# Reordering the projections on TensorE and the stage copies on ScalarE in a Mamba and attention kernel

## The edit

On PE, `rows(T + 1)` is issued ahead of the sum in slot 0 of step T, `dt_in(T + 1)` in slot 1 ahead of the sum in slot 2, and `mean(T + 2)` and `z(T + 1)` after that sum; the convolution goes ahead of the sum in the slots in which both stand, and two sums are one slot later. `dt_in` and `z` change places in the use of their PSUM banks, so their waits are changed too. On ACT, the copy of the rows is in slot 0 instead of 1, the absolute value of dt in slot 2 instead of 3, the copy of z in slot 4 instead of 1, the logarithm of the norm in slot 3 instead of 2, and the first `conv_exp` and `conv_log` are one slot later. No instruction is added or taken away.

```diff
@@ ScalarE, in the loop over s of step T @@
                     if s == 0 and head:
                         square(T + 2)
-                    if s == 1 and tail:
+                    if s == 0 and tail:
                         rows_copy(T + 1)
+                    if s == 1 and tail and (T + 1) % BATCH == 0:
+                        diagonal((T + 1) // BATCH)
+                    if s == 2 and tail:
+                        dt_abs(T + 1)
+                    if s == 3 and tail:
+                        dt_exp(T + 1)
+                    if s == 3 and head:
+                        norm_log(T + 2)
+                    if s == 4 and tail:
                         z_copy(T + 1)
-                    if s == 2 and tail and (T + 1) % BATCH == 0:
-                        diagonal((T + 1) // BATCH)
-                    if s == 2 and head:
-                        norm_log(T + 2)
-                    if s == 3 and tail:
-                        dt_abs(T + 1)
-                        dt_exp(T + 1)
...
                     if s in (7, 11) and head:
                         conv_relu(T + 2, s // 11)
+                    if s in (8, 11) and head:
                         conv_exp(T + 2, s // 11)
-                    if s in (8, 13) and head:
+                    if s in (9, 13) and head:
                         conv_log(T + 2, s // 13)
@@ TensorE: conv @@
-                    wait(pe, S["rl_ready"], n)
+                    if n > 1:
+                        pe.wait_ge(S["zc_ready"], n)
+                    else:
+                        wait(pe, S["rl_ready"], n)
@@ TensorE: z @@
-                wait(pe, S["u0_ready"], n)
+                wait(pe, S["rl_ready"], n + 1 if n else 0)
@@ TensorE: dt_in @@
-                pe.wait_ge(S["zc_ready"], n + 1)
+                wait(pe, S["u0_ready"], n)
@@ TensorE: out_proj_of @@
                 if live(T + 2):
-                    pe.wait_ge(S["rl_ready"], T + 3)
+                    pe.wait_ge(S["zc_ready"], T + 3)
@@ TensorE, in the loop over s of step T @@
+                    if s == 0 and tail:
+                        rows(T + 1)
                     if s in (0, 2) and T:
                         sum_y(T - 1, SPAIRS - 2 + s // 2)
+                    if s == 1 and tail:
+                        dt_in(T + 1)
+                    if s == 2 and head:
+                        mean(T + 2)
+                    if s == 2 and tail:
+                        z(T + 1)
                     if s == 4:
                         skip(T)
                     if s == 4 and T:
                         out_proj_of(T - 1)
-                    if s in (5, 6, 8, 10, 12, 14):
-                        sum_y(T, (5, 6, 8, 10, 12, 14).index(s))
-                    if s == 0 and tail:
-                        rows(T + 1)
-                        z(T + 1)
-                    if s == 1 and head:
-                        mean(T + 2)
-                    if s == 2 and tail:
-                        dt_in(T + 1)
                     if s in (6, 7, 10, 11) and head:
                         conv(T + 2, s // 10, (s % 2 if s < 10 else s - 10,))
+                    if s in (5, 7, 8, 11, 12, 14):
+                        sum_y(T, (5, 7, 8, 11, 12, 14).index(s))
```

## What the kernel has to compute

```python
xz = jnp.einsum('bsd,ed->bse', x, ip_w)                 # x is the RMS norm of the residual
xi, z = jnp.split(xz, 2, axis=-1)
xi = silu(causal depthwise conv over 4 tokens of xi)    # 256 channels
xdbl = jnp.einsum('bse,fe->bsf', xi, xp_w)              # "rows": 8 of dt, 16 of B, 16 of C
dt, Bm, Cm = jnp.split(xdbl, [DR_, DR_ + DS_], axis=-1)
dt = jax.nn.softplus(jnp.einsum('bsr,er->bse', dt, dtp_w) + dtp_b)
dA = jnp.exp(dt[..., None] * A)
dBu = dt[..., None] * Bm[:, :, None, :] * xi[..., None]
h = da * h + dbu;  y = einsum('bes,bs->be', h, c)       # scan over the tokens, 16 states
y = (y + xi * Dp) * silu(z)
return jnp.einsum('bse,de->bsd', y, op_w)               # added to the residual
```

## Baseline

| What | Value |
|---|---|
| Median of the timed runs | 937.3 us |
| Profiled execution, time and span | 934.37 us, 932.6 us |
| PE busy | 781.1 us (84%) |
| DVE busy | 756.4 us (81%) |
| ACT busy | 640.7 us (69%) |
| POOL busy | 583.7 us (63%) |
| DVE idle before L1236, until ACT L964 | 34.3 us, mostly (33.8 us) |
| POOL L1410, one | 2766 ns, x128 |
| POOL L1398, one | 1548 ns, x128 |

### One profiled run, no edit

The page is one execution under the profiler, slowest core; times in us unless marked ns, Lnnn a source line. Parts: engine busy times, 40 slices in busy tenths (PEclk is TensorE's granted clock), DMA queues, the critical chain, the costliest instruction groups (busy, mean ns, idle before and its releaser), DMA issues.

```text
span 932.6 us, 10834 instructions
## 1 busy us (share of the span) xinstructions
PE 781.1 (84%) x3124; PEld 503.9 (54%) x3124; DVE 756.4 (81%) x1111; ACT 640.7 (69%) x1408; POOL 583.7 (63%) x302
## 2 busy tenths in 40 slices
PE   5587887877988988889888677587899999989978
PEld 2254554544545545556455455355566665558943
DVE  1388999999899999999999999994887786847723
ACT  4586877878778777877787887663675566635423
POOL 2189999999999999999999889994000000014300
PEclk9689999998989889899899998989999999999989
DMA  3557442632525416335254164300000000000000
GB/s 110 227 204 236 174 171 94 226 136 97 184 79 230 171 57 214 137 110 184 67 207 170 65 225 171 102 1 0 1 1 1 0 0 1 1 1 1 1 0 23
DMA packets 16077, 95.11 MB, mean 102 GB/s; under 512 B 3188, under 2 KB 5592, under 8 KB 7832
## 3 DMA queue, kind: packets, MB, share of 16 engines
q1 hardware_dynamic: 16024, 94.48, 28.1%
HBM read 93.30 MB, written 1.18 MB: 101 GB/s over the span
## 4 chain that ended last, share of the span: by engine, by line
PE 34%; DVE 15%; issue 7%; ACT 4%; POOL 1%; DVEq 0%; ACTq 0%
DVE hs L1228 4%; PE psum L1505 4%; DVE psum L1246 3%; PE psum L723 3%; PE psum L300 3%; PE psum L694 3%; PE psum L716 3%; PE psum L705 3%; PE psum L294 2%; DVE hs L1236 2%; PE psum L867 1%; PE psum L809 1%; PE psum L799 1%; PE psum L789 1%; PE psum L1497 1%
## 5 line engine op out<-in xcount | busy, mean ns | idle before, releaser
L1505 PE MATMUL psum<-hc,ident 128*128 128x320 f32 (+1 forms) x1024 | 316.6, 459 | 80.9 <-POOL hc L1410 80.6
L1410 POOL TENSOR_TENSOR hc<-hs,bc 128x1280 f32<-128x1280 f32 (+1 forms) x128 | 354.1, 2766 | 46.2 <-DVE hs L1236 23.8
L1505 PEld LDWEIGHTS psum<-hc,ident 128*128 128x128 f32 x1024 | 204.0, 204 | 184.8 <-POOL hc L1410 115.6
L1236 DVE TENSOR_TENSOR_SCAN hs<-psum,drive 128x320 f32<-128x320 f32 x256 | 207.1, 809 | 34.3 <-ACT psum L964 33.8
L1398 POOL TENSOR_TENSOR drive<-uu,bc 128x640 f32<-128x640 f32 x128 | 198.1, 1548 | 23.4 <-DVE uu L1284 23.4
L1228 DVE TENSOR_TENSOR_SCAN hs<-drive,psum 128x640 f32<-128x640 f32 x128 | 187.8, 1467 | 0.1
L964 ACT ACTIVATE psum<-dt,nega 128x320 f32<-128x320 f32 x256 | 134.5, 525 | 51.7 <-DVE hs L1236 51.4
L974 ACT ACTIVATE drive<-dt,nega 128x319 f32<-128x319 f32 x256 | 127.9, 548 | 0.0
L408 POOL COPY dt<-hs 128x256 f32<-128x256 f32 (+1 forms) x8 | 3.1, 398 | 182.8 <-DVE hc L377 170.4
L1246 DVE TENSOR_TENSOR psum<-psum,bc 128x640 f32<-128x640 f32 x128 | 103.1, 805 | 0.1
L1456 PE MATMUL psum<-hn,wtap 128*128 128x320 f32 x256 | 81.2, 464 | 12.2 <-DVE xi L1262 8.2
(11 more groups left out here) (151 smaller groups left out, 1139.5 us busy)
## 6 DMA issues: line engine op xcount, KB each, us to landing
bc<-x_scratch SPq DMA_DIRECT2D x64, 1280.0 KB, 6.6
wtap<-w_taps SPq DMA_DIRECT2D x4, 512.0 KB, 6.9
win<-w_in SPq DMA_DIRECT2D x4, 256.0 KB, 6.1
wq<-w_q SPq DMA_DIRECT2D x2, 512.0 KB, 8.9
x_scratch<-xd SPq DMA_DIRECT2D x16, 40.0 KB, 1.5
h<-xT SPq DMA_DIRECT2D x1, 512.0 KB, 4.0
wout<-w_out SPq DMA_DIRECT2D x4, 128.0 KB, 5.9
wk<-w_k SPq DMA_DIRECT2D x1, 512.0 KB, 8.4
```

Source lines behind the costliest of these rows:

```text
L1236: V.tensor_tensor_scan(hs[:, 1, idx % OUTS, :], bank(DA1_BANK), dbu1[:, s % NBUF, :], 0.0, ALU.mult, ALU.add).then_inc(S["scan1_done"], 1)
L1410: pool.tensor_tensor(hc[:, :, slot_of(T, p), lo:], hs[:, :, slot_of(T, p), lo:], c_s, ALU.mult)\
L1505: i = mm(bank(Y_BANK + hf, lo), ident[:, :], hc[:, hf, slot_of(T, p).start + k, lo:], start=False, stop=p == SPAIRS - 1 and k == PAIR - 1)
```

## A guess before measuring

DVE sets the pace, with POOL limiting the gain: a step falls from 37.55 to 35.3 to 35.5 us, about 2.1 us less in each of 14 steps, 29 us. So 937.3 - 29 = 908 us, between 902 and 919 us.

## Timing with the edit

New time over old: 0.9957, so close to no change.

The changed kernel took 932.14 us (median of 11 runs, 928.9 to 937.77), the kernel before 937.21 us (935.2 to 938.12). The medians are 5.1 us apart. The ratio of the two is 0.9957, with an interval of 0.9942 to 0.9973, which is 4 us, give or take 1.5, where 29 were forecast. The profiled execution took 930.09 us (span 927.1 us). The code stands a few lines lower now: the half-1 scan is L1239, the gating product L1298, the sums L1511, the row projection L1477 and the dt projection L1493.

A forecast was written before the change was run, and what follows sets the result against it.

The forecast's parts named there:

- The row projection needs only data that are a step old, so it can run in PE's gap before the sum: On PE at the step's start: the row projection moves ahead of the sum, taking its 2.00 us wait from ACT's queue.
- PE's last sum, behind the dt projection, may also hold the gating product for up to 0.6 us: On PE at the step's end: the last sum, queued behind the dt projection, may delay DVE's gating product, up to 0.6 us.
- the 4.31 us: On PE: duration read for the second-to-last sum of the step before, after which the row projection came.
- The wait of 2.2 us for the decay goes: On DVE before one half-1 scan: the 2.18 us wait for a late ACT decay goes, about 2.1 us less a step.
- some 13 waits of 2.2 us: On DVE up to 640 us: 13 of 32 such waits, 33.8 us in all; the rest under half a microsecond.
- a gain in 14 steps: In the Mamba part: about 2.1 us less in each of 14 steps, 29 us in all.
- The small stalls should go too: On DVE: waits under half a microsecond go, as the first convolution exponential no longer stands ahead of a decay on ACT.
- What limits the gain is POOL: On POOL in the Mamba step: eight pairs of states cost some 34.8 us, level with DVE's 34.95 us without its waits.
- 34.8 us had been forecast as its least: On POOL: eight pairs of states cost 35.3 us, some 34.8 us as the two instructions of a pair overlap slightly.

## Afterwards

### Why the prediction was wrong

The forecast was 908 us, within 902 to 919 us; 932.1 us were measured. The direction was right and the size of the gain was not: 5 us of 29 by the medians, 4 us by the ratio.

The main cause: in most steps TensorE falls to half clock just where the new order has put VectorE's gating product (the product with the gate z) at the end of a chain on TensorE. The chain is the row projection, a sum over the states, the dt projection and the last sum. In a step with full clock throughout, the changed kernel needed 34.9 us. In its usual step the granted clock was 0.91, the sum behind the row projection took 3.7 to 3.9 us instead of 2.4 us, and the step took 37.6 us, as before the change. With three matmuls by a zero matrix put into each of two idle gaps of TensorE, and the order left as it is, the clock was 1.00 from 80 to 440 us, the steps took 34.9 us and the kernel 910.7 us. That is 21 us (932.1 - 910.7) that half clock held back. VectorE's waits on TensorE ahead of the gating product fell from 21.6 to 5.6 us, of which 4.6 us are one wait at the end that every version has, and its waits for decays fell from 9.5 to 3.7 us.

- **"The row projection needs only data that are a step old, so it can run in PE's gap before the sum": wrong, and this is the step that failed first.** The row projection of step T+1, issued at the start of step T, waits for the second half of `xi` (the output of the convolution stage) of the same T+1, and VectorE makes that only among its last instructions of step T-1, so it is just ahead and not a step old. In the trace after the change it started 0.06 us after `xi` was done, TensorE stood idle for 2.36 us before it, and the sum behind it, whose input had been ready for 2.0 us, had to wait for it. The semaphore count in the code (`xi_ready` of 2n + 2) said so, and so did the old trace: there `xi` ended at 306.04 us, after the sum had started at 305.87 us.
- **"PE's last sum, behind the dt projection, may also hold the gating product for up to 0.6 us": mis-sized, 1.6 to 2.0 us in eight of eleven steps.** The row projection and its wait now come first, so the chain is row projection, sum, dt projection, last sum (1.42 + 3.92 + 1.34 + 2.42 us, started at 334.48 and ended at 343.37 us, while the product could have started at 341.50 us). The price of the slow sum was not what made the term too small: the forecast read it as 4.31 us, half clock included. Started as soon as its input was there, even such a sum would have held the product for about 0.6 us (an estimate: from the start of the sum to the end of the chain it took 343.37 - 335.83 = 7.54 us, with 4.31 instead of 3.92 us for the sum 7.93 us; from 305.87 us that ends at 313.80 us, and the old trace's product could have started at 315.39 - 2.18 = 313.21 us). What was missing is that the sum starts 2.0 us after its input is there. But the forecast took the 4.31 us as fixed, where the same work takes 2.42 us at full clock. At full clock the chain is about 1.5 us shorter, and the product waited for 0 to 0.2 us even with the late start.
- **"The wait of 2.2 us for the decay goes": right, but counted too high.** The waits for decays fell from 33.8 to 9.5 us, and 17.0 us came back ahead of the gating product. The forecast took some 13 waits of 2.2 us and a gain in 14 steps. The old trace has 15 waits of 0.95 to 2.18 us, 27.4 us together, only three of them of 2.18 us, and none over 0.6 us after 502 us, in the last, shorter steps. With the product put one scan later the kernel took 927.0 us, since 1.1 us of waiting for a decay behind the dt projection was left: both ends of the chain are close to one another.
- **"The small stalls should go too": half right.** With half clock the second half of the convolution took 4.1 us instead of 2.4 us and two decays came 0.44 and 0.40 us late. In the steps with full clock these waits for decays were gone.
- **"What limits the gain is POOL" (GpSimd): right, and only visible at full clock.** With the gaps filled, GpSimd was busy for 120.0 of 120 us in three windows, and a step in which it also makes a layer's taps (2.4 us) took 37.1 instead of 34.9 us. 34.8 us had been forecast as its least.
- **The two parts of the change.** With the convolution part put back the kernel took 936.5 us, no different from before (0.9999, 0.9976 to 1.0022). So the measured 4 us seem to need the convolution part. With it the product did not wait for long in three of eleven steps; without it there was no such step. Why those three steps keep the clock up in the chain was not settled; one of them has the same gaps of 2.0 us (2.04 and 2.03 us). The start of the chain counts as well as the clock: with eight added matmuls in the first gap the clock was 1.00, but the row projection began 1.95 us after `xi` was there, the product waited 1.45 us in twelve steps, and the kernel took 937.6 us. An order with the row projection behind the sum again and the rest of the change kept was not run, so what the late start alone costs is open.

On the clock, the Trainium skill, page "TensorE: Matmul & The Clock Gate", Part 1, says that "the default state is throttled, and activity releases the throttle". By that rule, work without any use should keep the clock up, and the runs agree: with zeros times data in the gaps the granted clock was 1.00 from 80 to 440 us (from 80 to 520 us with more of them), where it had been 0.96, 0.96 and 0.91 over the same three windows without them.

### What to carry to other kernels

Before a wait is priced from a trace, compare the duration of the matmuls in it with the same matmuls elsewhere: where they differ by nearly two, part of the wait is the clock. Here a new order that left TensorE idle ahead of its critical chain kept that part. When work is moved to the front of an in-order queue, look up which instruction makes its last input and when; if that is only just ahead, all that stands behind the moved work waits as well. In this kernel idle gaps of 2 us ahead of the chain that bounds the step were worth filling with matmuls that add zero, but only with as much as the gap holds: 1.8 us in each gap gave 910.7 us, and 4.5 us in the first of them gave 937.6 us.

### What the runs showed of the hardware

In the changed kernel half clock came after gaps of TensorE of only 2.0 to 2.4 us, and in the kernel before with added matmuls, whose larger gaps were filled, also behind one of 1.1 us (4.1 us for two groups that take 2.4 us at full clock). The same gaps did not always bring it. In the changed kernel two gaps of 2.03 and 2.04 us in the step of 87.8 to 122.7 us left the clock at 1.00, and the step took 34.9 us; the step of 159.3 to 196.9 us with gaps of 2.04 and 2.36 us had a clock of 0.91 and took 37.6 us; and after a gap of 2.67 us, at 213.29 us, the clock stayed at 1.00. The changed kernel's time also varies more than that of the kernel before, and mostly with its mean clock: 928.9 us at 0.935 to 937.8 us at 0.921 over 11 executions, against 935.2 to 938.1 us before. Matmuls with a stationary matrix of zeros kept the clock up all the same: from 80 to 440 us it was 1.00 with them and 0.96, 0.96 and 0.91 without, over three windows of 120 us.
